# A recommendation model with counted and gathered embedding tables: 90 counted pairs instead of 80, all z copies on ScalarE, other spans

## The diff under test

The spans become six, with two groups in the first and the last; 90 pairs of a kept table and a group are counted in place of 80 (the sum over the spans of groups x tables), which makes 720 units in place of 640, and 163 pairs of tables are gathered in place of 168. ScalarE makes all copies to z, except in the last span, where it makes half and VectorE the other half; there the products of the four turns go to three pairs of PSUM banks in turn, so that only the last turn waits for a copy. The four count banks become one tensor, still copied two by two. `raw` lies in the memory of `vec`, the ring of sums has four places, and the stores of the split tables are issued by ScalarE's queue.

```diff
--- before.py
+++ after.py
@@ -17,18 +17,18 @@
 CHUNKS = 98
 HALF = CHUNKS // 2
 EIGHT = 8
-SPANS = ((1, 6), (2, 4), (3, 4), (3, 6), (3, 4), (2, 6), (2, 6))
+SPANS = ((2, 6), (3, 6), (3, 4), (3, 6), (3, 6), (2, 6))
 MASK_RING = 8
 AHEAD = 5
 FETCH_RING = 8
-SUMS_RING = 3
+SUMS_RING = 4
 PIECES = 3
 PART = 7
 RAW_RING = 4
 SHARES = (1, 1, 2, 2, 2, 2, 1, 1, 1, 1, 1, 1)
 STAGES = len(SHARES)
-ACT_SAMPLES, DVE_SAMPLES = (0, 1, 2), (3,)
-US_HEAD, US_PAIR, US_SPLIT, US_STEP, US_DENSE, US_MARGIN = 6.0, 10.1, 15.0, 6.6, 30.0, 14.0
+ACT_SAMPLES, DVE_SAMPLES = (0, 1, 2, 3), ()
+US_HEAD, US_PAIR, US_SPLIT, US_STEP, US_DENSE, US_MARGIN = 6.0, 10.1, 24.0, 6.4, 30.0, 14.0
 
 
 def dlrm_kernel(nc, dense, sparse_idx, kept_idx, emb, kept_rows, bw0, bb0, bw1, bb1, bw2, bb2, tw0x, tw0z, tb0, tw1, tb1,
@@ -53,7 +53,7 @@
     lanes = P
     vectors = tables + 1
     assert 2 * dim == P and vectors <= Q and CHUNKS * P >= rows_per_table
-    assert sum(size for size, _ in SPANS) == groups and SPANS[0] == (1, MOST_KEPT)
+    assert sum(size for size, _ in SPANS) == groups and SPANS[0][1] == MOST_KEPT
     h1, h2 = bw0.shape[1], bw1.shape[2]
     t1, t2 = tw0x.shape[1], tw1.shape[2]
     kb1, kb2, kt1, kt2 = h1 // P, h2 // P, t1 // P, t2 // P
@@ -107,14 +107,15 @@
             units_before.append(sum(span_units[:s + 1]) + span_units[s + 1] * part // (size * sum(SHARES)))
     assert units_before[-1] == units and HALF % PART == 0
     first_halves = 2 * MOST_KEPT
+    units_per_half = blocks * SPANS[0][0]
     parts = HALF // PART
 
     def units_after_stage(g, stage):
         return units_before[g * STAGES + stage + 1]
 
     def z_shares(g, turn, samples, other):
-        if g == groups - 1:
-            samples = samples[:2] + other[:max(0, 2 - len(samples))]
+        if span_of[g] == len(spans) - 1:
+            samples = samples[:2] or other[:2]
         copies = [(r, q) for r in samples for q in range(4)]
         begin, end = units_before[g * STAGES + 2 + turn], units_after_stage(g, 2 + turn)
         parts = max(1, end - begin)
@@ -124,10 +125,11 @@
     landed_at_stage = []
     at = US_HEAD + 2 * US_PAIR + US_SPLIT * first_halves
     for g in range(groups):
-        at = max(at, US_HEAD + US_PAIR * fetch_end[g])
+        at = max(at, US_HEAD + US_PAIR * (fetch_end[g] - 3))
         for stage in range(STAGES):
             landed = int((at - US_HEAD - US_MARGIN) / US_PAIR)
-            landed_at_stage.append(min(max(landed, fetch_end[g]), len(fetches)))
+            needed = fetch_end[g] - (tables - kept_of[span_of[g]]) // 2 + len(octets[0]) if stage == 0 else fetch_end[g]
+            landed_at_stage.append(min(max(landed, needed), len(fetches)))
             at += US_DENSE / STAGES
             at += US_STEP / blocks * (units_before[g * STAGES + stage + 1] - units_before[g * STAGES + stage])
 
@@ -165,7 +167,6 @@
         code_mask = sb("code_mask", [P, MASK_RING, mask_columns], BF16)
         counts = sb("counts", [P, 2, HALF, lanes], BF16)
         table = sb("table", [P, 2, HALF, PIECES * dim], BF16)
-        raw = sb("raw", [P, RAW_RING, PART, dim])
         kept_raw = sb("kept_raw", [P, 2, widest, PIECES * dim])
         kept_sums = sb("kept_sums", [P, 2, widest, MOST_KEPT, dim])
 
@@ -176,6 +177,7 @@
         x_sb = corner[0:dim + 1, t1:t1 + lanes]
         y = corner[0:1, t1 + lanes:t1 + 3 * lanes].rearrange("a (n p) -> a n p", n=2)
         vec = sb("vec", [P, lanes // 2, Q])
+        raw = vec.rearrange("p a b -> p (a b)")[:, 0:RAW_RING * PART * dim].rearrange("p (n c d) -> p n c d", n=RAW_RING, d=dim)
         z = sb("z", [P, column_sets, lanes])
         bw1_sb = sb("bw1_sb", [P, kb1, h2])
         bb1_sb = sb("bb1_sb", [P, kb2])
@@ -191,7 +193,7 @@
         th1 = sb("th1", [P, kt1, lanes])
         th2 = sb("th2", [P, kt2, lanes])
 
-        count_ps = [ps(f"count_ps{n}", [P, 2, 512]) for n in range(2)]
+        count_ps = ps("count_ps", [P, 4, 512])
         kept_ps = ps("kept_ps", [P, 2, 512])
         work_ps = ps("work_ps", [P, 8, P])
 
@@ -247,16 +249,22 @@
 
         block = ctx.enter_context(nc.Block())
 
-        def z_from(r, q):
-            return work_ps[r * Q:(r + 1) * Q, :, r * Q + q:r * Q + columns:4].rearrange("p (h n) j -> p j h n", h=2)
-
-        def counts_to(v, half):
+        def z_bank(g, turn):
+            if span_of[g] < len(spans) - 1:
+                return work_ps
+            banks = (count_ps[:, 0:2, :], count_ps[:, 2:4, :], kept_ps[:, :, :])[turn % 3]
+            return banks.rearrange("p a (b c) -> p (a b) c", c=P)
+
+        def z_from(bank, r, q):
+            return bank[r * Q:(r + 1) * Q, :, r * Q + q:r * Q + columns:4].rearrange("p (h n) j -> p j h n", h=2)
+
+        def counts_to(v, begin, end):
             i, j = divmod(v, blocks)
-            first = lookups_block * j + 2 * EIGHT * half
-            return counts[:, i % 2, :, first:first + 2 * EIGHT].rearrange("p c (q b) -> p q c b", q=2)
-
-        def counts_from(half):
-            return count_ps[half][:, :, 0:mask_columns].rearrange("p q (c b) -> p q c b", b=EIGHT)
+            first = EIGHT * (4 * j + begin)
+            return counts[:, i % 2, :, first:first + EIGHT * (end - begin)].rearrange("p c (q b) -> p q c b", b=EIGHT)
+
+        def counts_from(begin, end):
+            return count_ps[:, begin:end, 0:mask_columns].rearrange("p q (c b) -> p q c b", b=EIGHT)
 
         def kept_out(at):
             return kept_ps[:, at // 2, at % 2 * PIECES * dim:(at % 2 + 1) * PIECES * dim]
@@ -282,10 +290,6 @@
                              kept_rows[:, k // 2, k % 2 * HALF + j * PART:k % 2 * HALF + (j + 1) * PART, :]
                              ).then_inc(raw_in[b % RAW_RING], 16)
 
-            def store_half(k):
-                sp.wait_ge(low_made, parts * (k + 1))
-                sp.dma_start(split_rows[k], table[:, k % 2, :, :].rearrange("p c d -> p (c d)")).then_inc(split_out[k % 2], 16)
-
             def load_half(k):
                 s, u = uses[k // 2]
                 sp.wait_ge(multiplied, half_end[k - 2])
@@ -299,8 +303,6 @@
             sp.dma_start(row_ids[:, 1:groups, :], idx_by_lane[:, 1:groups, 0:per_group]).then_inc(idx_rest, 16)
             for b in range(RAW_RING, first_halves * parts):
                 load_part(b)
-                if b >= parts + RAW_RING - 1 and (b - RAW_RING + 1) % parts == 0:
-                    store_half((b - RAW_RING + 1) // parts - 1)
                 if b == 3 * parts:
                     sp.dma_start(tw0x_sb[0:dim, :], tw0x).then_inc(top_loaded, 16)
                     sp.dma_start(tw0x_sb[dim:dim + 1, :], tb0.rearrange("(a n) -> a n", a=1)).then_inc(top_loaded, 16)
@@ -309,7 +311,6 @@
                     sp.dma_start(tb1_sb[:, :], tb1).then_inc(top_loaded, 16)
                     sp.dma_start(tw2_sb[:, :, :], tw2).then_inc(top_loaded, 16)
                     sp.dma_start(tb2_sb[:, :], tb2.rearrange("(a n) -> a n", a=1)).then_inc(top_loaded, 16)
-            store_half(first_halves - 1)
             for n in range(2):
                 sp.wait_ge(split_out[n], 16 * MOST_KEPT)
             for k in range(first_halves, 2 * len(uses)):
@@ -357,7 +358,8 @@
                 act.wait_ge(counted, v + 1)
                 if r == 0 and i >= 2:
                     act.wait_ge(multiplied, i - 1)
-                act.activation(counts_to(v, 0), counts_from(0), ACT.Copy).then_inc(low_copied, 1)
+                act.activation(counts_to(v, 0, 2), counts_from(0, 2),
+                               ACT.Copy).then_inc(low_copied, 1)
 
             def make_high(b):
                 k = b // parts
@@ -378,6 +380,10 @@
                         make_mid(parts * k + j - 1)
                 if end == parts:
                     make_mid(parts * (k + 1) - 1)
+
+            def store_half(k):
+                act.wait_ge(low_made, parts * (k + 1))
+                act.dma_start(split_rows[k], table[:, k % 2, :, :].rearrange("p c d -> p (c d)")).then_inc(split_out[k % 2], 16)
 
             def kept_units(begin, end):
                 for unit in range(begin, end):
@@ -414,7 +420,7 @@
                     if n == 0:
                         act.wait_ge(z_done, turns * g + turn + 1)
                     for r, q in copies:
-                        last = act.activation(z_to(turn, r, q), z_from(r, q), ACT.Copy)
+                        last = act.activation(z_to(turn, r, q), z_from(z_bank(g, turn), r, q), ACT.Copy)
                 last.then_inc(z_copied_act, 1)
 
             def finish(g):
@@ -430,10 +436,12 @@
             for v in range(blocks):
                 copy_counts(v)
             for unit in range(units_before[0]):
-                k, r = divmod(unit, blocks)
+                k, r = divmod(unit, units_per_half)
                 kept_units(unit, unit + 1)
+                if r == 0:
+                    store_half(k)
                 if k + 1 < first_halves:
-                    split_parts(k + 1, parts * r // blocks, parts * (r + 1) // blocks)
```

(42 more changed lines are left out.)

## The program it belongs to

```python
def _dlrm_forward(dense_x, sparse_idx, emb_tables, bot, top):   # 2048 samples, 26 tables of 12500 x 64, 4 lookups
    x = dense_x
    for W, b in bot:                                            # 13 -> 512 -> 256 -> 64
        x = relu(x @ W.T + b)
    E = vmap(lambda tab, ix: tab[ix].sum(axis=1), in_axes=(0, 1), out_axes=1)(emb_tables, sparse_idx)
    Tcat = concatenate([x[:, None, :], E], axis=1)              # 27 vectors of 64
    Z = einsum('bim,bjm->bij', Tcat, Tcat)
    li, lj = tril_indices(27, k=-1)
    h = concatenate([x, Z[:, li, lj]], axis=1)                  # 64 + 351
    for i, (W, b) in enumerate(top):                            # 415 -> 512 -> 256 -> 1
        h = h @ W.T + b
        h = sigmoid(h) if i == len(top) - 1 else relu(h)
    return h
```

## Where the time went without the edit

| | us |
|---|---|
| median of 3 runs | 1754.4 (1751.63 to 1757.19) |
| the profiled execution | 1751.77, span 1750.0 |
| TensorE matmuls busy | 1371.6 (78%) |
| VectorE busy | 1301.8 (74%) |
| GpSimd busy | 1274.6 (73%) |
| ScalarE busy | 883.6 (50%) |
| mean granted TensorE clock | 0.917 of full speed |

### Its profile

The page is one execution under the profiler, slowest core; times in us unless marked ns, Lnnn a source line. Parts: engine busy times, 40 slices in busy tenths (PEclk is TensorE's granted clock), DMA queues, the critical chain, the costliest instruction groups (busy, mean ns, idle before and its releaser), DMA issues.

```text
span 1750.0 us, 34782 instructions
## 1 busy us (share of the span) xinstructions
PE 1371.6 (78%) x13592; PEld 1049.8 (60%) x13592; DVE 1301.8 (74%) x2467; ACT 883.6 (50%) x1692; POOL 1274.6 (73%) x1353
## 2 busy tenths in 40 slices
PE   3666768898888988888897878888887868889514
PEld 1333446676766767676676767766676757667414
DVE  6677777878788787878878786777878777886223
ACT  3455545646456464554646473645555445463302
POOL 7777657677777777777777777777777777777770
PEclk9778779999999999999999999999999989999656
DMA  5766766444234334234334242324544444452110
GB/s 179 274 216 219 252 211 229 170 169 138 88 133 138 100 121 137 89 132 137 101 120 138 83 138 83 134 86 138 180 150 139 138 137 152 179 188 88 27 27 3
DMA packets 69114, 243.17 MB, mean 139 GB/s; under 512 B 26734, under 2 KB 37758, under 8 KB 59597
## 3 DMA queue, kind: packets, MB, share of 16 engines
q1 hardware_dynamic: 25348, 196.10, 30.1%
q0 software_dynamic: 43008, 44.13, 10.5%
q10 hardware_dynamic: 598, 0.73, 0.1%
HBM read 211.95 MB, written 28.91 MB: 138 GB/s over the span
## 4 chain that ended last, share of the span: by engine, by line
POOL 36%; PE 24%; issue 16%; DVE 16%; DMA 6%; ACT 3%; SPq 0%; POOLq 0%; DVEq 0%; ACTq 0%
POOL fetched L340 36%; PE kept_ps L671 12%; DVE counts L476 7%; PE count_ps L653 4%; DMA raw<-in_kept_rows 4%; PE work_ps L749 2%; PE work_ps L737 2%; DVE sums L484 2%; DVE raw L490 1%; DVE vec L528 1%; DVE table L495 1%; DVE code_mask L468 1%; PE work_ps L681 1%; DVE z L538 1%; ACT table L368 1%
## 5 line engine op out<-in xcount | busy, mean ns | idle before, releaser
L340 POOL DMA_INDIRECT fetched<-in_emb,row_ids x1344 | 1273.1, 947 | 433.6 <-issue 405.3
L360 ACT ACTIVATE counts<-count_ps 128x784 bf16<-128x784 f32 x640 | 527.4, 824 | 618.2 <-PE count_ps L653 601.8
L671 PE MATMUL kept_ps<-table,counts 128*128 128x192 bf16 x7840 | 803.1, 256 | 7.6 <-DVE table L495 5.3
L671 PEld LDWEIGHTS kept_ps<-table,counts 128*128 128x128 bf16 x7840 | 649.2, 101 | 134.9 <-issue 130.0
L476 DVE CAST counts<-count_ps 128x784 bf16<-128x784 f32 x640 | 622.6, 973 | 118.2 <-PE count_ps L653 101.5
L653 PE MATMUL count_ps<-code_mask,lo_mask 32*128 32x392 bf16 x2560 | 235.0, 346 | 143.3 <-DVE counts L476 120.9
L653 PEld LDWEIGHTS count_ps<-code_mask,lo_mask 32*128 32x128 bf16 x2560 | 78.1, 91 | 266.6 <-issue 245.0
L468 DVE TENSOR_SCALAR code_mask<-ramp,kept_code 128x392 bf16<-128x392 f16 x640 | 217.5, 340 | 0.0
L417 ACT ACTIVATE z<-work_ps 32x56 f32<-32x56 f32 x752 | 192.5, 256 | 28.8 <-PE work_ps L737 17.6
L484 DVE TENSOR_REDUCE sums<-fetched 128x128 f32<-128x512 f32 x168 | 172.1, 1032 | 40.9 <-DMA fetched<-in_emb,row_ids 39.1
L737 PE MATMUL work_ps<-vec 64*128 64x112 f32 x1024 | 84.2, 310 | 65.5 <-DVE z L538 38.5
(11 more groups left out here) (55 smaller groups left out, 571.6 us busy)
## 6 DMA issues: line engine op xcount, KB each, us to landing
table<-split_rows SPq DMA_DIRECT2D x60, 2352.0 KB
split_rows<-table SPq DMA_DIRECT2D x12, 2352.0 KB, 9.4
fetched<-in_emb,row_ids POOLq DMA_INDIRECT x1344
raw<-in_kept_rows SPq DMA_DIRECT2D x84, 224.0 KB, 3.1
tw0z_sb<-in_tw0z SPq DMA_DIRECT2D x1, 1792.0 KB
row_ids<-in_sparse_idx SPq DMA_DIRECT2D x1, 660.0 KB, 9.1
bw_sb<-in_bw ACTq DMA_DIRECT2D x1, 512.0 KB
tw_sb<-in_tw SPq DMA_DIRECT2D x1, 512.0 KB
```

The costliest lines, as they stand in the source:

```text
L340: pool.indirect_dma_start(out=fetched[:, n % FETCH_RING, t, l, :], out_offset=None, in_=emb_rows, in_offset=bass.IndirectOffsetOnAxis(ap=r ...
L360: act.activation(counts_to(v, 0), counts_from(0), ACT.Copy).then_inc(low_copied, 1)
L671: last = pe.matmul(kept_out(at), counts[:, i % 2, c, :], table[:, k % 2, c, :], start=(at % 2 == 0 and h == 0 and c == 0), stop=(h == 1 an ...
```

## Measured

Run time went up by 2.3%.

The changed kernel takes 1795.0 us, median of 4 runs (1791.4 to 1797.7), beside 1753.7 us for the kernel before: 1.0231 times as long, with a 95% interval of 1.0209 to 1.0254. It is slower by 41 us, and outside the range that was forecast.

A forecast was written before the change was run, and what follows sets the result against it. The prediction took the gathers to bound the kernel before and the counted work the changed one: counting ends at 1612 + 53 + 54 - 35 = 1684 us, plus 60 for the last two groups, 1744 us; range 1700 to 1790, 8 times in 10.

The forecast's parts named there:

- The counted work becomes the bound: Whole kernel: gathers alone would allow 1700 us, while counting 720 units instead of 640 ends at 1684 us with two groups following.
- 60 us for the last two groups: After counting ends: two groups without counted units, about 34 us each before, some 7 us a group saved by three banks.
- the two middle terms: Between splitting and the last two groups: 54 us added for 32 new units, 35 us taken back for VectorE's relief.
- VectorE without its copies to z gives TensorE 35 us of waiting back: Counted stretch: TensorE waited 120.9 us for VectorE's count copies; without z copies there, 35 us come back.
- A unit among the dense stages costs 1.7 us: Groups after the splitting: about 1.7 us per counted unit, so 32 of the new units cost 54 us.
- The 48 new units of the splitting stage cost 1.1 us each: Splitting of the tables: 52 units took 265 us, much of it waiting; 48 more add 53 us.
- Five gathered pairs less let the gathers end 50 us earlier: GpSimd's gathers: 10.0 us a pair, 163 pairs instead of 168, so the gathers alone would allow 1700 us.
- Three bank pairs save some 7 us in a group of the last span: Last products: a turn took 4.4 us where its matmuls took 2.07; three banks save some 7 us a group.
- The other side: Splitting units cost 1.7 us too and ScalarE's z copies eat VectorE's relief: about 1800 us; slower overall was given 0.35.

## Looking back

### Why the prediction was wrong

The kernel became slower because the change moved its bound from the gathers to the counted work and then added to that work more than it could hide. Gathers are the pairs of tables whose rows GpSimd fetches; counted work is done by TensorE, VectorE and ScalarE in units, eight to a counted table and group of 128 samples. The kernel before ended on its gathers, which finished at 1709 us, while its counting was over at 1620 us. The change takes 5 of 168 gathered pairs away and adds 80 counted units to 640. Counting now ends at 1723 us and the gathers at 1639 us. With the old spans alone put back (the runs of groups that share one pass over the counted tables, and with them 640 units), the rest of the change took 1739 us beside 1748 us for the kernel before; with 48 of the 80 units taken out again it took 1728 us, 63 us less than the changed kernel. Those two runs show the cause.

- *The counted work becomes the bound.* Right, and it decided the outcome. The sum built on it failed in its terms. It said: counting ends at 1612 us before, 53 us for the 48 new units in the first stage, where the tables are split, 54 us for the other 32, 35 us back from VectorE, and 60 us for the last two groups: 1744 us. Measured, by the first transposes of the groups, were 1620, 43, 60 for the two middle terms together, and 68: 1791 us.
- *VectorE without its copies to z gives TensorE 35 us of waiting back.* This is the step that failed. TensorE did wait 121 us for VectorE's count copies, but the z copies did not disappear: they went to ScalarE, the engine that copies the other half of the counts and that also has to finish before the next matmuls. TensorE's waits for VectorE's copies fell by 60 us against a kernel that shares the z copies, and its waits for ScalarE's rose by 63. In a turn (one of the four sets of products of a group, after which z is copied) a unit then took 1.9 us on ScalarE and 1.5 us on TensorE, so groups with 32 units went from 78 to 81 up to 82 to 87 us; groups with 48 units won 1 us. With the copies shared again, three to one, the kernel took 1.0168 times the kernel before instead of 1.0231, and the counted stretch was 17 us shorter. So the term was a loss of some 17 us where a gain of 35 was forecast. Those 52 us are the miss: the profiled span was 47 us above the forecast, and the errors of the other terms come to -5. The 17 us are read from the profiles; by the ratios of the times it is 11 us, and with 84 counted pairs the same sharing gave 27 us. Of the 17 us some 12 are not waiting but TensorE's own matmuls, at a mean granted clock of 0.96 instead of 0.97; that the clock would fall stood nowhere in the forecast, and why it fell stays open. ScalarE's busy share, 50% before and 56% after, is an average: within the turns of the groups with 32 units it had no room.
- *A unit among the dense stages costs 1.7 us.* A little high: groups with 72 and 48 units in the changed kernel differ by 35.5 us, 1.48 us a unit, and taking 48 units out of its first two groups gave 71 us there.
- *The 48 new units of the splitting stage cost 1.1 us each.* Slightly high: the stage is 43 us longer, 0.9 us each. With the old spans put back it was 2 us longer than before, so the other parts of the change are not in it. The units fill waits of the splitting: TensorE was busy for 223 of 311 us there, before for 167 of 267.
- *Five gathered pairs less let the gathers end 50 us earlier.* They ended 70 us earlier, which did not matter, since they were no longer the bound. Beside the 50 us of the pairs, GpSimd's waits for VectorE's sums fell from 27.2 to 1.2 us.
- *Three bank pairs save some 7 us in a group of the last span.* Right: from the first products to the product with z the last group took 10.9 us where it had taken 19.3, and in the kernel with the old spans, which ends on its gathers as before, the time after the last gather fell by 9 us. The last two groups still took 68 us and not 60, 36 and 32 us one after the other. That they took 34 us each before, from which the forecast started, was read from no row, and with 7 us off each it would have given 54 and not 60.
- *The other side*, about 1800 us if ScalarE's copies eat the relief and the new units of the splitting stage cost 1.7 us, came near the time by luck: its first half happened and went further, its second did not happen.

The changed z copy is not cheaper on either engine: 257 ns on ScalarE in the changed kernel and 258 ns on VectorE in the kernel before. The Trainium skill, "VectorE: DVE Perf Modes", in the section on the TRN2 errata, gives (172 + 56) / 1.2 = 190 ns and (120 + 56) / 0.96 = 183 ns for such a copy out of PSUM, estimates from its table; the trace agrees that the two engines cost about the same, and its copies are some 70 ns above both; the measured times decide.

It stays open how much of the 43 us that the middle stretch lost beyond the z copies is the 32 other new units alone, since the kernel before also waited there a few times for gathers; that was not run apart.

### What to carry to other kernels

Where two streams run beside each other and one ends the kernel, work moved from one to the other pays only until they meet: date the end of each in the trace, price a unit of each in the stretch where it will run, and move no more than closes the gap. Here 84 counted pairs with the old sharing of the copies took 0.972 of the time before, and 90 pairs with all copies on one engine 1.023. Do not credit an engine's relief before adding the same copies to the engine that takes them, within the shortest stage in which both must finish: its share of busy time over the whole kernel did not show that here, where 60 us less waiting for one engine became 63 us more for the other.

### What the runs showed of the hardware

Adding work made TensorE faster at the work it had. With nearly twice the units among the splitting of the tables its mean granted clock over that stage rose from 0.81 to 0.93, and the 84 products that place the high pieces of the tables there took 440 ns each before and 388 after:

```profile
L681 PE MATMUL work_ps<-table,identity 128*128 128x448 bf16 x84 | 37.0, 440 | 71.2 <-ACT table L368 47.5
L690 PE MATMUL work_ps<-table,identity 128*128 128x448 bf16 x84 | 32.6, 388 | 45.4 <-ACT table L370 34.2
```

With the old spans put back, and all else changed, the clock was 0.79 and they took 438 ns, so it was the added units. The clock has two levels, 1.2 and 2.4 GHz: in the kernel before, the same twelve multiplies took 2.08 us at 270.5 us, where the granted clock was 0.50 of full speed, and 1.10 us at 281.9 us, where it was 1.00. The Trainium skill, "TensorE: Matmul & The Clock Gate", Part 1, lists the lower rate for the idle engine and the higher for the busy one; the traces agree, with TensorE busy for 63% of that stage before and 72% after. The added units there cost 0.9 us each, less than the 1.48 us that they cost where TensorE is already busy; how much of the difference is the clock and how much the waits that they fill was not tested apart.
